# Expert blocks of 128 rows: one product for both parts of x, the halves summed afterwards

## The edit

For blocks of 128 rows, the up stage no longer multiplies the weights' high part by the high and by the low part of x in two products of 128 columns. The two parts lie in one tile, and one product of 256 columns (`up_half`) puts their results side by side in the PSUM bank; the weights' low part is multiplied by the high part of x as before and added to the first half. ScalarE copies the second half to SBUF (`copy_half`), VectorE adds it to the first (`h_sum`), and silu waits for that sum. The copy of a pair also waits for the sum of the pair before it, as there is one copy buffer. Blocks of 256 rows are as before, but for constant increments of the two new semaphores.

```diff
             y_rows = sb("y_rows", [P, RT, D])
             moved = sb("moved", [P, 2 * CH * NG])
             shift = sb("shift", [P, 2 * CH * NG])
-            sb("under_x_in", [P, 384])
+            h_part = sb("h_part", [P, 2, P])
+            sb("under_x_in", [P, P])
             stage = sb("stage", [P, W1 + W2])
             ew_hi = [sb("w_hi0", [P, W1 + W2], F32R)]
             ew_lo = [sb("w_lo0", [P, W1 + W2], F32R)]
             x_rows = sb("x_rows", [P, RT, D])
-            x_hi = sb("x_hi", [P, KD, ROWS], F32R)
-            x_lo = sb("x_lo", [P, KD, ROWS], F32R)
+            x_both = sb("x_both", [P, 2, KD, ROWS], F32R)
+            x_hi, x_lo = x_both[:, 0], x_both[:, 1]
             eh_hi = sb("h_hi", [P, KF, ROWS], F32R)
             eh_lo = sb("h_lo", [P, KF, ROWS], F32R)
             ew_hi.append(sb("w_hi1", [P, W1 + W2], F32R))
...
                 nc.scalar.activation(h_ps[p][:], h_ps[p][:], ACT.Silu)\
                     .then_inc(es["h_act_ready"], 1)
 
+            def copy_half(i, p):
+                act.wait_ge(es["h_done"], pairs * i + p + 1)
+                act.wait_ge(es["h_summed"], pairs * i + p)
+                h = h_ps[p][:].rearrange("p (n a t) -> p n a t", n=2, a=2)
+                nc.scalar.activation(h_part[:], h[:, :, 1], ACT.Copy).then_inc(es["h_copied"], 1)
+
             def silu_half(i, p):
-                act.wait_ge(es["h_done"], pairs * i + p + 1)
+                act.wait_ge(es["h_summed"], pairs * i + p + 1)
                 if p == 0:
                     act.wait_ge(es["y_done"], i + 1)
                 h = h_ps[p][:].rearrange("p (n t) -> p n t", n=2)[:, :, 0:P]
...
                     nc.scalar.activation(share[:, 1], gap_all[:], ACT.Exp).then_inc(es["share_exp"], 1)
 
             act.wait_ge(s["counts_link"], 1 + COUNT_LINKS)
+            act.sem_inc(es["h_copied"], pairs * EARLY)
 
             def whole(e, par, items, first):
                 slot = entry(act, SLOT + e, 0, RT * (MAX_ITEMS - 1))
                 with act.Fori(0, items) as g:
                     i = first + g
+                    act.sem_inc(es["h_copied"], pairs)
                     for p in range(pairs):
                         silu(i, p)
                     x_parts(i + 1)
...
                 slot = entry(act, SLOT + e, 0, RT * (MAX_ITEMS - 1))
                 with act.Fori(0, halves) as g:
                     i = first + g
+                    copy_half(i, 0)
                     for p in range(pairs):
+                        if p + 1 < pairs:
+                            copy_half(i, p + 1)
                         silu_half(i, p)
                     x_parts(i + 1)
                     at = slot + g if items is None else slot + RT * items + g
...
                                                 x_rows[:, r, k * P:(k + 1) * P], ident[:])
                 t.then_inc(es["xt_done"], 1)
 
-            def up(par, p, ranked=None, rows=ROWS):
+            def up(par, p, ranked=None):
                 w1h = ew_hi[par][:, 0:W1].rearrange("p (k f) -> p k f", k=KD)
                 w1l = ew_lo[par][:, 0:W1].rearrange("p (k f) -> p k f", k=KD)
                 for n in range(2):
                     f = 2 * p + n
-                    out = h_ps[p][:, n * ROWS:n * ROWS + rows]
+                    out = h_ps[p][:, n * ROWS:(n + 1) * ROWS]
                     for k in range(KD):
                         t = slice(f * P, (f + 1) * P)
-                        mm(out, w1h[:, k, t], x_hi[:, k, 0:rows], start=k == 0, stop=False)
-                        mm(out, w1h[:, k, t], x_lo[:, k, 0:rows], start=False, stop=False)
-                        r = mm(out, w1l[:, k, t], x_hi[:, k, 0:rows], start=False, stop=k == KD - 1)
+                        mm(out, w1h[:, k, t], x_hi[:, k], start=k == 0, stop=False)
+                        mm(out, w1h[:, k, t], x_lo[:, k], start=False, stop=False)
+                        r = mm(out, w1l[:, k, t], x_hi[:, k], start=False, stop=k == KD - 1)
                     if n == 0 and ranked is not None:
                         ranks(ranked)
+                r.then_inc(es["h_done"], 1)
+
+            def up_half(par, p):
+                w1h = ew_hi[par][:, 0:W1].rearrange("p (k f) -> p k f", k=KD)
+                w1l = ew_lo[par][:, 0:W1].rearrange("p (k f) -> p k f", k=KD)
+                for n in range(2):
+                    f = 2 * p + n
+                    both = h_ps[p][:, n * ROWS:(n + 1) * ROWS]
+                    for k in range(KD):
+                        t = slice(f * P, (f + 1) * P)
+                        mm(both.rearrange("p (a t) -> p a t", a=2), w1h[:, k, t], x_both[:, :, k, 0:P],
+                           start=k == 0, stop=False)
+                        r = mm(both[:, 0:P], w1l[:, k, t], x_hi[:, k, 0:P], start=False, stop=k == KD - 1)
                 r.then_inc(es["h_done"], 1)
 
             def down(i, par, tiles=RT):
...
                     pe.wait_ge(es["x_lo_ready"], KD * (i + 1))
                     for p in range(pairs):
                         pe.wait_ge(es["h_lo_ready"], pairs * i + 1)
-                        up(par, p, rows=P)
+                        up_half(par, p)
                     x_transposes(i + 1)
                     down(i, par, tiles=1)
 
...
                 dve.wait_ge(es["h_act_ready"], n + 1)
                 tt(flat(eh_lo[:, 2 * p:2 * p + 2]), h_ps[p][:],
                    flat(eh_hi[:, 2 * p:2 * p + 2]).bitcast(F32), ALU.subtract).then_inc(es["h_lo_ready"], 1)
+
+            def h_sum(i, p):
+                dve.wait_ge(es["h_copied"], pairs * i + p + 1)
+                h = h_ps[p][:].rearrange("p (n t) -> p n t", n=2)[:, :, 0:P]
+                tt(h, h, h_part[:], ALU.add).then_inc(es["h_summed"], 1)
 
             def h_low_half(i, p):
                 n = pairs * i + p
...
             def whole(e, par, items, first):
                 with dve.Fori(0, items) as g:
                     i = first + g
+                    dve.sem_inc(es["h_summed"], pairs)
                     dve.wait_ge(es["y_done"], i + 1)
                     for p in range(pairs):
                         h_low(i, p)
...
                 with dve.Fori(0, halves) as g:
                     i = first + g
                     dve.wait_ge(es["y_done"], i + 1)
+                    h_sum(i, 0)
                     for p in range(pairs):
+                        if p + 1 < pairs:
+                            h_sum(i, p + 1)
                         h_low_half(i, p)
                     x_parts(i + 1)
 
+            dve.sem_inc(es["h_summed"], pairs * EARLY)
             experts(dve, whole, rest)
 
 
```

More of the change, by code:

```diff
@@ L314, in whole_layer @@
             "w_in", "w0_split", "w_split", "w_ready", "pad_filled", "x_in", "xt_done", "x_hi_ready",
-            "x_lo_ready", "h_done", "h_act_ready", "h_hi_ready", "h_lo_ready", "y_done", "y_out",
+            "x_lo_ready", "h_done", "h_copied", "h_summed", "h_act_ready", "h_hi_ready", "h_lo_ready", "y_done", "y_out",
             "y_stored", "pool_passed", "pe_passed", "w8_in", "share_exp", "share_link", "ffn_w_ready")}
```

## The program it belongs to

```python
def moe(x, gate_w, w1, w2):            # x: 4096 x 256; w1: 8 x 1024 x 256; w2: 8 x 256 x 1024
    logits = xf @ gate_w.T
    vals, idx = lax.top_k(logits, TOP_K)
    wts = jax.nn.softmax(vals, axis=-1)
    combine = jnp.sum(jax.nn.one_hot(idx, NUM_EXPERTS, dtype=x.dtype) * wts[..., None], axis=1)
    h = silu(jnp.einsum('td,efd->tef', xf, w1))
    eo = jnp.einsum('tef,edf->ted', h, w2)
    out = jnp.einsum('ted,te->td', eo, combine)
```

## Where the time went without the edit

| what | value |
|---|---|
| median of 3 runs | 1143.39 us |
| profiled execution: time, span | 1134.86 us, 1133.2 us |
| TensorE (PE) busy | 1070.4 us, 94% |
| VectorE (DVE) busy | 688.7 us, 61% |
| ScalarE (ACT) busy | 584.1 us, 52% |
| TensorE's share of the chain that ended last | 82% |
| up products of the experts, L1236 to L1238 | 608 each |
| ScalarE idle ahead of L807 (silu, 128-row blocks) | 22.7 us, 17 times |
| granted TensorE clock, 460 to 900 us | 1.00 |

### Profiler output for the unedited kernel

The page is one execution under the profiler, slowest core; times in us unless marked ns, Lnnn a source line. Parts: engine busy times, 40 slices in busy tenths (PEclk is TensorE's granted clock), DMA queues, the critical chain, the costliest instruction groups (busy, mean ns, idle before and its releaser), DMA issues.

```text
span 1133.2 us, 21926 instructions
## 1 busy us (share of the span) xinstructions
PE 1070.4 (94%) x7400; PEld 976.2 (86%) x7401; DVE 688.7 (61%) x1696; ACT 584.1 (52%) x1264; POOL 443.0 (39%) x365
## 2 busy tenths in 40 slices
PE   4699999999999998888999999999999999999995
PEld 3588888888888887788999999999999997888885
DVE  4777878787878785765323232323323267898975
ACT  2565656556555562354444444444445456566553
POOL 1544435656656563465404042222310507354101
PEclk9899999999999998899999999999999999999998
DMA  3050101010101103167313131313131323123001
GB/s 118 6 178 14 43 1 53 29 57 25 61 25 57 43 19 112 38 212 245 116 42 117 42 111 42 116 42 111 45 108 46 107 76 96 58 80 121 20 19 56
DMA packets 41307, 82.30 MB, mean 73 GB/s; under 512 B 6032, under 2 KB 30992, under 8 KB 39952
## 3 DMA queue, kind: packets, MB, share of 16 engines
q1 hardware_dynamic: 24480, 36.78, 9.8%
q0 software_dynamic: 7440, 35.66, 9.3%
q10 hardware_dynamic: 9312, 8.92, 2.3%
HBM read 47.26 MB, written 33.03 MB: 71 GB/s over the span
## 4 chain that ended last, share of the span: by engine, by line
PE 82%; DVE 5%; issue 4%; ACT 3%; POOL 3%; DMA 2%; SPq 1%; ACTq 0%; POOLq 0%; DVEq 0%
PE e_bank L1236 6%; PE e_bank L1237 6%; PE e_bank L1238 6%; PE e_bank L1255 5%; PE e_bank L1253 5%; PE e_bank L1254 5%; PE bank L1186 5%; PE bank L1143 5%; PE f_bank L1390 4%; PE f_bank L1389 4%; PE bank L1029 4%; PE bank L1031 3%; PE bank L1030 3%; PE bank L1139 3%; PE bank L1116 3%
## 5 line engine op out<-in xcount | busy, mean ns | idle before, releaser
L1663 DVE TENSOR_TENSOR e_h_lo<-e_bank,e_h_hi 128x512 fp32r<-128x512 f32 x120 | 82.6, 691 | 216.1 <-ACT e_bank L799 216.0
L1236 PE MATMUL e_bank<-e_x_hi,e_w_hi 128*128 128x256 f32 (+1 forms) x608 | 171.7, 282 | 3.0 <-issue 3.0
L1237 PE MATMUL e_bank<-e_x_lo,e_w_hi 128*128 128x256 f32 (+1 forms) x608 | 171.1, 281 | 0.0
L1238 PE MATMUL e_bank<-e_x_hi,e_w_lo 128*128 128x256 f32 (+1 forms) x608 | 171.1, 281 | 0.0
L524 POOL TENSOR_TENSOR la_t<-la_parts,le 128x1024 fp32r<-128x1024 f32 x64 | 123.1, 1931 | 117.8 <-DVE la_parts L1505 34.3
L1253 PE MATMUL e_bank<-e_w_hi,e_h_hi 128*128 128x256 f32 x544 | 157.2, 289 | 0.8 <-DVE e_h_lo L1663 0.8
L1255 PE MATMUL e_bank<-e_w_hi,e_h_lo 128*128 128x256 f32 x544 | 154.1, 283 | 0.0
L1254 PE MATMUL e_bank<-e_w_lo,e_h_hi 128*128 128x256 f32 x544 | 154.0, 283 | 0.0
L1236 PEld LDWEIGHTS e_bank<-e_x_hi,e_w_hi 128*128 128x128 f32 x608 | 116.7, 192 | 4.4 <-issue 4.4
L1237 PEld LDWEIGHTS e_bank<-e_x_lo,e_w_hi 128*128 128x128 f32 x608 | 116.8, 192 | 0.0
L1238 PEld LDWEIGHTS e_bank<-e_x_hi,e_w_lo 128*128 128x128 f32 x608 | 116.8, 192 | 0.0
(11 more groups left out here) (274 smaller groups left out, 2734.9 us busy)
## 6 DMA issues: line engine op xcount, KB each, us to landing
e_stage<-in_w POOLq DMA_DIRECT2D x9, 2048.0 KB, 8.1
e_x_rows<-sent_rows SPq DMA_DIRECT2D x30, 256.0 KB, 2.7
back_rows<-e_y_rows ACTq DMA_DIRECT2D x30, 256.0 KB, 2.2
back_rows<-zeros SPq DMA_DIRECT2D x20, 256.0 KB, 3.3
x_in<-in_x SPq DMA_DIRECT2D x8, 512.0 KB, 4.1
x_res_dram<-x_res SPq DMA_DIRECT2D x8, 512.0 KB, 2.8
f_res<-x_res_dram SPq DMA_DIRECT2D x8, 512.0 KB, 3.8
out<-f_out_t SPq DMA_DIRECT2D x7, 512.0 KB, 2.9
```

Of the source, the lines that this page charges most:

```text
L1236: mm(out, w1h[:, k, t], x_hi[:, k, 0:rows], start=k == 0, stop=False)
L1237: mm(out, w1h[:, k, t], x_lo[:, k, 0:rows], start=False, stop=False)
L1238: r = mm(out, w1l[:, k, t], x_hi[:, k, 0:rows], start=False, stop=k == KD - 1)
L1663: tt(flat(eh_lo[:, 2 * p:2 * p + 2]), h_ps[p][:], flat(eh_hi[:, 2 * p:2 * p + 2]).bitcast(F32), ALU.subtract).then_inc(es["h_lo_ready"], 1)
```

## Timing with the edit

New time over old: 1.0107, so slower.

The changed kernel takes 1153.37 us (median of 10 runs, 1145.75 to 1158.20), the kernel before 1141.21 us on the same chips (10 runs, 1134.76 to 1144.83): slower, by a ratio of 1.0107 with a 95% interval of 1.0074 to 1.014. The profiled execution of the changed kernel took 1149.03 us, with a span of 1147.4 us. The slowdown of 1.1% is small beside the spread of either kernel's runs, but the interval excludes 1.

What follows compares the result with a forecast made beforehand. The prediction took the chain behind a late ScalarE, not TensorE's products, to end the 128-row blocks: seven lose +5 to +7 us, the eighth may gain 1.1, net +4 to +6, giving 1148 us, range 1142 to 1152.

Steps and rivals of the forecast that it cites:

- What TensorE saves: Up stage of 128-row blocks: about 3.7 us of products instead of 5.3, 1.6 us less a block, 13 us over eight.
- ScalarE reaches the block no sooner: Start of the chain in a 128-row block: ScalarE still arrives only at 864.14, so the shorter up stage doesn't move it.
- The longer chain of copy, sum, silu and low part: ScalarE and VectorE in 128-row blocks: pairs about 1.0 us apart instead of 0.57, low parts from 866.6 to 869.3.
- The step that failed: End of a 128-row block: last six down products end near 870.1 instead of 869.43, next x parts ready near 870.5.
- 0.7 us lost per late block: Loss in each of seven blocks that start an expert's tail, about 1.0 with costlier hand-overs: +5 to +7 us.
- The gain forecast for the eighth block: The one 128-row block that follows another such block: it may gain 1.1 us.
- The strongest way to the other side: 128-row blocks: ScalarE ready earlier or hand-overs hidden, removed products count in full, 1130 us; chance of faster 0.12.

## Looking back

### Why the direction was right and the size wrong

The main cause of the measured outcome: in 128-row blocks, ScalarE's copy and VectorE's sum, put ahead of silu for each of the four pairs of tiles, made the last low part of the hidden layer, for which the block's last down products wait, come later (8.2 to 8.5 us after the block's start in six of the eight blocks, against 6.7 before; 10.0 in expert 0's), and the next block's up stage followed that low part at an unchanged distance of mostly 2.3 to 2.9 us. Over the eight blocks that made 13.9 us, of which 13.3 were the later low parts. With copy and sum left out the blocks took 17.3 us less than in the changed kernel, and with ScalarE made to arrive 1.4 us earlier in six of them 10.4 us less.

- What TensorE saves was forecast as 1.6 us a block; measured 1.65 (transposes 3.66 us into the block instead of 5.31). Right.
- That ScalarE reaches the block no sooner was right: 3.35 us into it before, 3.34 after, in the last block. It is its reads of the table that hold it up: without two of them it came 1.95 us into the block.
- The longer chain of copy, sum, silu and low part was forecast with pairs 1.0 us apart and the last low part 8.5 us into the block; measured 0.95 us apart and 8.2 to 8.5. Right, but for expert 0's block, where it came after 10.0 us: there VectorE was late too, its first sum 1.81 us after the start of the copy (0.42 us in the last block).
- The step that failed is what follows the last low part: "the last six down products, 0.72 us, then end near 870.1", the next block's x parts (the high and low part of its input) ready near 870.5, "0.7 us lost per late block". This took the time from the last low part to the next up stage to be six products and the x parts, 1.2 us, and put TensorE's reads of the next expert's bounds at nothing. Measured: 2.3 to 2.9 us behind seven of the eight blocks, before as after, since TensorE leaves the loop and makes those reads only behind the last low part. In the last block it was 2.34 us before, so the forecast let about 1.1 us of the delay be taken up by slack that was not there: the later low part counted in full, 1.5 to 2.0 us a block and 3.6 in expert 0's, where 0.7 to 1.0 was forecast. With those reads placed ahead of the block, and TensorE's loop over experts written out, the stretch shrank to 1.27 us, close to the 1.2 forecast, and the kernel from 1153.4 to 1145.8 us. How much of that is the reads and how much the end of the loop stays open.
- The Trainium skill, in "Perfetto Trace Analysis", section "Sequencer Loop", says that an engine's sequencer takes its instructions one after another, queues those for the engine, and carries out control instructions itself. The trace agrees for the reads: TensorE's queue records them, 0.30 us each, at 868.2 and 868.9 before and at 882.5 and 883.2 after, one behind the other and in both kernels from 0.7 us behind the last low part of that block.
- The gain forecast for the eighth block, the second one of one expert, was 1.1 us; it lost 0.15 (9.08 to 9.23 us). There ScalarE came early and the last low part was only 0.15 us later, and the same 2.39 us stood behind it. The shorter up stage could not end the block sooner, as the low part and those 2.39 us set its end.
- The strongest way to the other side, that the removed products count in full and the time is 1130 us, did not come about even with copy and sum left out: 1137.5 us, 3.4 us less in the blocks than before. The up stage did not set the end of most blocks; only in the one that ScalarE reached early did the saving then count in full (9.08 to 7.44 us).
- The half clock that appeared in six of the eight down stages, at 0.50 for 3 us in the last one, looks like a cause and was none to speak of: with the idle time filled by unused products the clock stayed at full speed and the blocks took 1.55 us less, 1.0 of it in the one block behind which no table is read; the kernel took 1156.9 us in four runs, so it gained nothing that shows.

In sum a loss of 4 to 6 us was forecast, and 12.2 us were measured against the kernel before on the same chips, 1141.2 us. That the time, 1153.4 us, lies just above the range of 1142 to 1152 is in part luck: the forecast started from 1143.4 us. The eight blocks account for the loss, 13.9 us in the profiled executions: 10.2 us in six of them, 3.6 in expert 0's, 0.15 in the one forecast to gain 1.1. The hint stood in the profile before: ahead of the next up stage, with the down products ended, TensorE was idle for 0.23 us in the last block and 3.0 us over seven blocks, with nothing in it that the page names.

```profile
L1236 PE MATMUL e_bank<-e_x_hi,e_w_hi 128*128 128x256 f32 (+1 forms) x608 | 171.7, 282 | 3.0 <-issue 3.0
```

A stage that ends in such an idle time is not set by its products.

### What to carry to other kernels

Before work is taken off the busiest engine, ask what starts its next stage; here it was a wait and the table reads queued behind it, and 1.65 us of products saved a block gave 0.4 us a block on average even with the added copy and sum left out. A step added to a chain between two engines counted in full here, because TensorE's own slow instructions (the loop's end and the reads of bounds) stood behind the wait for that chain. Look for such instructions in the queues' rows, and put them ahead of the last wait.

### What the runs showed of the hardware that was not expected

A read of the table takes about 0.30 us on TensorE's queue by its own record, yet the reads follow each other 0.7 us apart, with register work of 0.16 us by its own record between them; two reads taken away on ScalarE brought it forward by 1.39 us.

The granted clock fell to 0.50 behind idle stretches of TensorE of 1.5 to 3.3 us, in six of eight blocks, but not each time: in expert 4's block an idle stretch of 1.53 us left it at 1.00, in the last block it fell behind one of the same 1.53 us. With the table reads moved ahead of the blocks, an idle stretch of 2.22 us in expert 0's block left it at 1.00 too. What decides this stays open.
